# Causal attention in an adaLN block: nine probability transposes a head instead of twelve, with live rows of one query tile copied over masked rows of the other

## The chip, the cores and the metric

The kernel runs on the 8 cores of one Trainium2 chip. Every core computes its own share and no core talks to another. The time is that of the slowest core, in device microseconds; a run's profile is that of its slowest core. The engines are called as in the profile: PE is TensorE (PEld its weight loads), DVE is VectorE, ACT is ScalarE, POOL is GpSimd and SP is SyncE, which issues the DMAs.

## The reference, cut to what matters

```python
h = _layernorm(x) * (1 + ca) + sa
q, k, v = h @ Wq + bq, h @ Wk + bk, h @ Wv + bv     # 16 heads of 128, x is [2, 1024, 256]
q, k = apply_rotary(pos, q * scale), apply_rotary(pos, k)
sim = einsum('bhid,bhjd->bhij', q, k)
sim = where(causal, -max, sim)                      # key j > query i is masked
out = einsum('bhij,bhjd->bhid', softmax(sim), v)
x = x + ga * (out @ Wo + bo)
...                                                 # a second layernorm and a small mixture of experts
```

## The kernel before, in words

Each core takes one of the two batch rows and 256 of its 1024 queries: of every block of 128 tokens, the 32 whose place modulo 4 is the core's number. The queries form two tiles of 128 rows. Tile 0 (early) holds the core's queries of token blocks 0 to 3 and sees the first 512 keys; tile 1 (late) holds those of blocks 4 to 7 and sees all 1024. A tile therefore has four groups of 32 rows, one group to a block, and a group is masked for the key blocks behind its own.

All products are made in three passes of a high and a low half (`PASSES`), so most results leave PSUM twice: ACT writes the high half (`..._hi`), and then DVE subtracts it from the same PSUM bank and writes the low half (`..._lo`).

For a head h the steps are: `keys` and `queries` (PE), rotation (`keys_rotate`, `queries_rotate` on DVE, the swap of halves by DMA, the sums by `add_keys` on POOL and `queries_add` on DVE), their halves (`keys_hi`, `queries_hi` on ACT, `lo_keys` on POOL, `queries_lo` on DVE), `score` (PE, 6 matmuls of 512 keys for the late tile and 3 for the early one), `maximum` (DVE: adds the mask and writes the shifted scores into `probs`), `exponential` (ACT), `turn_probs` (PE: 128x128 transposes of `probs` into PSUM in three turns of four: the early tile's 4 key blocks, the late tile's first 4 and its last 4), `probs_hi` (ACT) and `probs_lo` (DVE). After an odd head, `gather` multiplies the transposed probabilities of both heads of a pair with the tokens `h_tok`, 48 matmuls for the 2 halves of the channels and the 8 key blocks; `gathered_hi`/`gathered_lo` evict the result, and `values` and `project` of that pair follow inside the next pair, with `values_hi`/`values_lo` between them and `accumulate` (DVE) behind.

Each engine's program is an order written out by hand: an engine runs its list from the front and waits at semaphores (`exp_done`, `pt_hi`, `pt_lo`, `t_ready`, `max_done`), so whatever stands behind a waiting instruction waits too. The loop over heads works two heads ahead on keys and queries; an even and the following odd head make one pair. Heads 14 and 15 have an order of their own at the end. The line numbers in the profile are those of the functions below, since each helper records its operation on one line; the scores, the transposes and the evictions of the probabilities are L447, L465, L684 and L906, the gather is L481, the rotation of keys L892, the maximum L882, `queries_add` L925 and `queries_lo` L929.

## Time and profile before

| | |
|---|---|
| runs (slowest core) | 246.3 and 247.24 us, median 246.77 us |
| the profiled execution's own time | 245.48 us |
| span of its slowest core (core 6) | 243.7 us; the other cores 237.9 to 242.0 us |
| PE, PEld busy | 225.2 us (92%), 198.6 us (82%) |
| DVE, POOL, ACT busy | 194.3 us (80%), 156.0 us (64%), 132.6 us (54%) |

Times are from the start of the span on core 6. The own time of the profiled execution holds the span and some 1.8 us around it. Matmuls overlap, so the length of one matmul is longer than what it adds; what a group adds is read from the start of one row to the start of the next. On DVE and ACT, too, a row without a wait starts some 0.07 to 0.1 us before the one ahead of it ends.

### The profile page before, as it was taken

How to read it: one execution, taken by the hardware profiler on the slowest of the kernel's cores; microseconds unless marked ns; L12 is line 12 of the kernel's file. 1: busy time of each engine (PE TensorE's matmuls, PEld its weight loads, DVE VectorE, ACT ScalarE, POOL GpSimd, SP SyncE). 2: the span in 40 equal slices, each digit the busy share in tenths (PEclk: the TensorE clock that was granted, in tenths of full speed). 3: DMA queues.
4: the chain of work that ended last, by engine and by line, in shares of the span. 5: the costliest groups of instructions: out<-in, count | busy, mean ns of one | idle time of the engine just before them, and what ended most of it. 6: DMA issues, size and time to landing. Idle time of an engine off the chain costs nothing. (4 is left out here: it accounts for less than half of the span.)

```text
span 243.7 us, 4088 instructions; the slowest of 8 cores (237.9 to 243.7 us)
## 1 busy us (share of the span) xinstructions
PE 225.2 (92%) x1340; PEld 198.6 (82%) x1340; DVE 194.3 (80%) x342; ACT 132.6 (54%) x266; POOL 156.0 (64%) x139
## 2 busy tenths in 40 slices
PE   6399689999899999999999999699999999999984
PEld 4397578698789998999899989588898888889872
DVE  3466887999999299939983999989977996893573
ACT  5158538653765386438644854345637465772441
POOL 2041624697976986798779879975679746858100
PEclk9659979999999999999999999979999999999999
DMA  4899425573046605451544153402720272110001
GB/s 116 230 226 297 115 67 130 129 212 115 0 114 171 189 7 136 123 148 26 140 108 121 40 147 83 120 0 59 193 54 0 63 189 54 44 44 0 3 1 43
DMA packets 22213, 24.72 MB, mean 101 GB/s; under 512 B 3904, under 2 KB 16688, under 8 KB 22192
## 3 DMA queue, kind: packets, MB, share of 16 engines
q1 hardware_dynamic: 22048, 24.46, 38.0%
q8 instruction: 11, 0.18, 0.3%
q14 instruction: 10, 0.08, 0.1%
q10 hardware_dynamic: 144, 0.00, 0.0%
HBM read 13.70 MB, written 0.26 MB: 57 GB/s over the span
## 5 line engine op out<-in xcount | busy, mean ns | idle before, releaser
L249 POOL TENSOR_TENSOR turn<-turn,swapped 128x512 f32<-128x512 f32 x31 | 40.8, 1317 | 20.6 <-DMA swapped<-turn 20.5
L254 POOL TENSOR_TENSOR kT_lo<-turn,kT_hi 128x512 fp32r<-128x512 f32 x29 | 39.3, 1365 | 13.6 <-ACT kT_hi L691 13.0
L892 DVE SCALAR_TENSOR_TENSOR turn<-work,bk_t,rot_k 128x1024 f32<-128x1024 f32 x32 | 40.7, 1272 | 2.5 <-DMA rot_q<-in_rot_q 1.8
L679 ACT ACTIVATE probs<-probs,neg_max 128x512 f32<-128x512 f32 (+1 forms) x32 | 30.0, 936 | 21.2 <-DVE neg_max L882 20.9
L882 DVE CUSTOM_DVE_ANT_0 probs<-scores,mask_t 128x512 f32<-128x512 f32 (+1 forms) x32 | 29.5, 947 | 4.9 <-PE scores L447 4.8
L911 DVE TENSOR_TENSOR gT_lo<-work,gT_hi 128x512 fp32r<-128x512 f32 x15 | 10.1, 687 | 19.7 <-ACT gT_hi L701 19.7
L481 PE MATMUL work<-pT_early_hi,h_tok_hi 128*128 128x512 f32 (+1 forms) x64 | 23.2, 363 | 0.4 <-DVE pT_early_lo L906 0.4
L701 ACT ACTIVATE gT_hi<-work 128x512 fp32r<-128x512 f32 x15 | 9.0, 598 | 26.7 <-PE work L481 26.7
L447 PE MATMUL scores<-kT_hi,qT_lo 128*128 128x512 f32 x48 | 19.9, 414 | 3.6 <-DVE qT_lo L929 3.6
L481 PE MATMUL work<-pT_early_hi,h_tok_lo 128*128 128x512 f32 (+1 forms) x64 | 22.6, 352 | 0.0
L481 PE MATMUL work<-pT_early_lo,h_tok_hi 128*128 128x512 f32 (+1 forms) x64 | 22.5, 352 | 0.0
L447 PE MATMUL scores<-kT_hi,qT_hi 128*128 128x512 f32 x48 | 20.4, 425 | 2.3 <-ACT qT_hi L697 1.7
L1159 POOL TENSOR_TENSOR wk_lo<-wk_raw,wk_hi 128x512 fp32r<-128x512 f32 x8 | 10.4, 1295 | 18.0 <-ACT wk_hi L652 18.0
L906 DVE TENSOR_TENSOR pT_early_lo<-turned,pT_early_hi 128x512 fp32r<-128x512 f32 x32 | 21.1, 677 | 0.5 <-ACT pT_early_hi L684 0.3
L684 ACT ACTIVATE pT_early_hi<-turned 128x512 fp32r<-128x512 f32 x32 | 18.7, 589 | 5.0 <-PE turned L465 5.0
L411 PE MATMUL work<-hT_hi,wk_hi 128*128 128x512 f32 x64 | 20.8, 407 | 0.1
L411 PE MATMUL work<-hT_lo,wk_hi 128*128 128x512 f32 x64 | 20.4, 400 | 0.0
L411 PE MATMUL work<-hT_hi,wk_lo 128*128 128x512 f32 x64 | 20.4, 400 | 0.0
L697 ACT ACTIVATE qT_hi<-turn_q 128x256 fp32r<-128x256 f32 x16 | 6.7, 416 | 24.0 <-DVE turn_q L925 24.0
L691 ACT ACTIVATE kT_hi<-turn 128x512 fp32r<-128x512 f32 x32 | 19.3, 622 | 0.8 <-DVE turn L249 0.8
L929 DVE TENSOR_TENSOR qT_lo<-turn_q,qT_hi 128x256 fp32r<-128x256 f32 x16 | 19.7, 1229 | 0.0
L465 PE MATMUL turned<-ident_t,probs 128*128 128x128 f32 x128 | 19.3, 275 | 0.2 <-ACT probs L679 0.2
(183 smaller groups left out, 645.2 us busy)
## 6 DMA issues: line engine op xcount, KB each, us to landing
swapped<-turn SPq DMA_DIRECT2D x64, 128.0 KB, 2.3
wk_raw<-in_L_attn_Wk SPq DMA_DIRECT2D x8, 256.0 KB, 2.8
wq_raw<-in_L_attn_Wq SPq DMA_DIRECT2D x8, 256.0 KB, 3.7
swapped_q<-turn_q SPq DMA_DIRECT2D x32, 64.0 KB, 2.0
wv_raw<-in_L_attn_Wv SPq DMA_DIRECT2D x8, 256.0 KB, 2.9
wo_raw<-in_L_attn_Wo SPq DMA_DIRECT2D x8, 256.0 KB, 3.1
swapped<-in_x SPq DMA_DIRECT2D x4, 256.0 KB, 5.9
wmod_late<-in_L_wmod SPq DMA_DIRECT2D x2, 512.0 KB, 10.7
```

The source lines that it names most:

```text
L249: engine.tensor_tensor(k_turned(h % 2, c), k_turned(h % 2, c), swapped[:, h % 2, c, :], ALU.add).then_inc(k_added, 1)
L254: engine.tensor_tensor(kT[1][:, h % 2, at], k_turned(h % 2, c), kT[0][:, h % 2, at], ALU.subtract).then_inc(k_lo, 1)
L411: mm = nc.tensor.matmul(out_ps[:, :], weight_at("k", x, h, kc, slice(e * DH, (e + 1) * DH)), hT[z][:, kc, c * CH:(c + 1) * CH], start=n == ...
L447: mm = nc.tensor.matmul(scores[t][:, c * CH:(c + 1) * CH], qT[x][:, h % 2, t * P:(t + 1) * P], kT[z][:, h % 2, c * CH:(c + 1) * CH], start ...
L465: mm = nc.tensor.transpose(out_ps[:, j * P:(j + 1) * P], probs[:, at:at + P], ident[:, :])
L481: mm = nc.tensor.matmul(out_ps[:, :, at:OWN], h_tok[x][:, j, k * P:(k + 1) * P], seen, start=j == 0 and n == 0, stop=j == JB - 1 and n == 2)
L679: nc.scalar.activation(prob_tile(t), prob_tile(t), ACT.Exp, bias=neg_max[:, h % 2, t:t + 1], scale=-1.0, accum_out=row_sum[:, h % 2, t:t + ...
L691: nc.scalar.activation(kT[0][:, h % 2, c * CH:(c + 1) * CH], k_turned(h % 2, c), ACT.Copy).then_inc(k_hi, 1)
L882: nc.vector.tensor_tensor_reduce(out=prob_tile(t), in0=scores[t][:, :], in1=mask[:, N - TILE_KEYS[t]:N], scale=-1.0, scalar=BIG, op0=ALU.a ...
L892: nc.vector.scalar_tensor_tensor(out=turn[:, h % 2, c], in0=src, scalar=bk[:, h:h + 1], in1=rot_k[:, :, c * CH:(c + 1) * CH], op0=ALU.add, ...
L906: nc.vector.tensor_tensor(pt_place(1, h, i), turn_bank(h, i)[:, :].rearrange("p (j x) -> p j x", x=P), pt_place(0, h, i), ALU.subtract).th ...
L929: nc.vector.tensor_tensor(qT[1][:, h % 2, :], turn_q[:, h % 2, 0, :], qT[0][:, h % 2, :], ALU.subtract).then_inc(q_lo, 1)
```

## The change

The first 512 tokens are laid out with their four blocks in reverse order (`BLOCKS`), so that row group g of the early tile sees the key blocks g to 3, while row group g of the late tile sees its blocks 0 to 4 + g. The masked blocks of the late tile (5 to 7 and fewer) and the live ones of the early tile in blocks 0 to 2 are then complementary: three copies of 32 rows (384, 256 and 128 columns) put the early rows into the late tile's masked places (`merge_tiles`), and 8 transposes of the late tile and one of the early tile's block 3 carry everything. The three turns are three transposes each. ACT copies in heads 0, 2, ..., 12, DVE in the odd heads and in head 14. The late tile is scored, maximised and exponentiated first. The last turn waits for the copies and stands behind `keys(h + 2, 1)`. Each gather takes key blocks 3 and 4 first (`GATHER_FIRST`, which need turn 1) and the other six after that (`GATHER_REST`, which need all three turns). The evictions of the probabilities have 384 columns instead of 512. The mask has a part for each tile (`mask_first`, `mask_last`), one more load at the start. The scores bank is no longer used for transposes, and the part from head 14 on has a new order.

```diff
-TURNS = ((0, 0), (1, 0), (1, GT))
+TURNS = (((1, 0), (1, 1), (1, 2)), ((1, 3), (0, 3), (1, 4)), ((1, 5), (1, 6), (1, 7)))
+GATHER_FIRST, GATHER_REST = (3, 4), (0, 1, 2, 5, 6, 7)
...
             def turn_probs(h, i):
-                t, j0 = TURNS[i]
-                pe.wait_ge(exp_done, QT * h + t + 1)
...
+                if i == 0:
+                    pe.wait_ge(exp_done, nth(h, 1))
+                    if h >= 1:
+                        pe.wait_ge(pt_lo, turn_count(h - 1, 2))
+                elif i == 1:
+                    pe.wait_ge(exp_done, QT * (h + 1))
+                    if h >= 1:
+                        pe.wait_ge(pt_lo, turn_count(h - 1, 1))
+                else:
+                    pe.wait_ge(merged, h + 1)
...
+                        pe.wait_ge(pt_lo, turn_count(h, 0))
...
+            def merge_tiles(h):
+                act.wait_ge(exp_done, QT * (h + 1))
+                for g in range(MERGED):
+                    rows = slice(g * OWN_IN_BLOCK, (g + 1) * OWN_IN_BLOCK)
+                    last = nc.scalar.activation(prob_tile(1)[rows, (JB - MERGED + g) * P:N],
+                                                prob_tile(0)[rows, g * P:MERGED * P], ACT.Copy)
+                last.then_inc(merged, 1)
...
+            def merge_tiles(h):
+                dve.wait_ge(exp_done, QT * (h + 1))
+                for g in range(MERGED):
+                    rows = slice(g * OWN_IN_BLOCK, (g + 1) * OWN_IN_BLOCK)
+                    last = nc.vector.tensor_reduce(prob_tile(1)[rows, (JB - MERGED + g) * P:N],
+                                                   prob_tile(0)[rows, g * P:MERGED * P].unsqueeze(2), AX.X, ALU.max)
+                last.then_inc(merged, 1)
```

The odd heads on DVE, from the rotation of the next pair's first keys (`turn<-work2`) on: `y` is `accumulate`, `turn_q<-work0` is `queries_rotate`. Before:

```order
L892 SCALAR_TENSOR_TENSOR turn<-work2,bk_t,rot_k 128x1024
L906 TENSOR_TENSOR pT_early_lo<-turned0,pT_early_hi 128x4x128
L900 SCALAR_TENSOR_TENSOR turn_q<-work0,bq_t,rot_q 128x512
L906 TENSOR_TENSOR pT_early_lo<-turned1,pT_early_hi 128x4x128
L906 TENSOR_TENSOR pT_late_lo<-scores0,pT_late_hi 128x512
L936 RECIPROCAL inv_sum<-row_sum 128x2
L947 SCALAR_TENSOR_TENSOR y<-work1,inv_sum,y 128x256 x2
L925 TENSOR_TENSOR turn_q<-turn_q,swapped_q 128x256
L892 SCALAR_TENSOR_TENSOR turn<-work2,bk_t,rot_k 128x1024
L929 TENSOR_TENSOR qT_lo<-turn_q,qT_hi 128x256
```

The same place on DVE after the change:

```order
L930 SCALAR_TENSOR_TENSOR turn<-work2,bk_t,rot_k 128x1024
L952 TENSOR_REDUCE probs<-probs 32x384
L952 TENSOR_REDUCE probs<-probs 32x256
L952 TENSOR_REDUCE probs<-probs 32x128
L944 TENSOR_TENSOR pT_lo<-turned0,pT_hi 128x3x128
L938 SCALAR_TENSOR_TENSOR turn_q<-work0,bq_t,rot_q 128x512
L944 TENSOR_TENSOR pT_lo<-turned1,pT_hi 128x384
L983 RECIPROCAL inv_sum<-row_sum 128x2
L994 SCALAR_TENSOR_TENSOR y<-work1,inv_sum,y 128x256 x2
L930 SCALAR_TENSOR_TENSOR turn<-work2,bk_t,rot_k 128x1024
L944 TENSOR_TENSOR pT_lo<-turned0,pT_hi 128x3x128
L972 TENSOR_TENSOR turn_q<-turn_q,swapped_q 128x256
```

The three copies have come in ahead of the evictions, and the third eviction has moved behind `accumulate` and the second rotation of keys, with `queries_add` and `queries_lo` behind it.

In the even heads on ACT, from the first exponential on (`oT_hi` is `values_hi`). Before:

```order
L679 ACTIVATE probs,row_sum<-probs,neg_max 128x512
L710 ACTIVATE oT_hi<-work2 128x256
L679 ACTIVATE probs,row_sum<-probs,neg_max 128x1024
L684 ACTIVATE pT_early_hi<-turned0 128x4x128
L684 ACTIVATE pT_early_hi<-turned1 128x4x128
L710 ACTIVATE oT_hi<-work1 128x256
L684 ACTIVATE pT_late_hi<-scores0 128x512
```

The same place on ACT after the change:

```order
L700 ACTIVATE probs,row_sum<-probs,neg_max 128x1024
L740 ACTIVATE oT_hi<-work2 128x256
L700 ACTIVATE probs,row_sum<-probs,neg_max 128x512
L714 ACTIVATE pT_hi<-turned0 128x3x128
L708 ACTIVATE probs<-probs 32x384
L708 ACTIVATE probs<-probs 32x256
L708 ACTIVATE probs<-probs 32x128
L740 ACTIVATE oT_hi<-work1 128x256
L714 ACTIVATE pT_hi<-turned1 128x384
L714 ACTIVATE pT_hi<-turned0 128x3x128
```

The first `values_hi` now stands behind the longer exponential, and the second behind the three copies.

The last two heads on DVE, from `values_lo(12)` or the evictions around it on (`oT_lo<-work0`). Before:

```order
L921 TENSOR_TENSOR oT_lo<-work0,oT_hi 128x256
L906 TENSOR_TENSOR pT_early_lo<-turned1,pT_early_hi 128x4x128
L936 RECIPROCAL inv_sum<-row_sum 128x2
L921 TENSOR_TENSOR oT_lo<-work1,oT_hi 128x256
L906 TENSOR_TENSOR pT_early_lo<-turned0,pT_early_hi 128x4x128
L906 TENSOR_TENSOR pT_early_lo<-turned1,pT_early_hi 128x4x128
L906 TENSOR_TENSOR pT_late_lo<-scores0,pT_late_hi 128x512
```

The same place on DVE after the change:

```order
L968 TENSOR_TENSOR oT_lo<-work0,oT_hi 128x256
L952 TENSOR_REDUCE probs<-probs 32x384
L952 TENSOR_REDUCE probs<-probs 32x256
L952 TENSOR_REDUCE probs<-probs 32x128
L983 RECIPROCAL inv_sum<-row_sum 128x2
L968 TENSOR_TENSOR oT_lo<-work1,oT_hi 128x256
L944 TENSOR_TENSOR pT_lo<-turned0,pT_hi 128x3x128
L944 TENSOR_TENSOR pT_lo<-turned1,pT_hi 128x384
L994 SCALAR_TENSOR_TENSOR y<-work2,inv_sum,y 128x256 x2
L994 SCALAR_TENSOR_TENSOR y<-work0,inv_sum,y 128x256 x2
L944 TENSOR_TENSOR pT_lo<-turned0,pT_hi 128x3x128
```

Head 15's copies have come in ahead of `values_lo(13)`, and its third eviction stands behind two `accumulate`. On PE that head's third turn now stands alone between `GATHER_FIRST` and `GATHER_REST`, and `project(12)` ahead of its first turn.

## Rows read from the trace of the kernel before

**Rows 1.** Stretches between first score matmuls; columns: length, busy us, clock, DMA.
```profile
58.40:83.77 25.37, 24.24 (x153) 21.48 (x152) 21.43 (x37) 13.88 (x28) 20.91 (x17) 1.00 0.40 102
...
107.67:131.58 23.91, 23.91 (x152) 21.63 (x152) 19.12 (x34) 13.89 (x28) 19.32 (x16) 1.00 0.38 101
...
155.50:183.42 27.92, 25.74 (x152) 22.81 (x152) 24.37 (x36) 14.11 (x28) 19.26 (x16) 0.94 0.26 67
```

**Rows 2.** PE in time order, heads 8 to 10; columns: start, length, what, [wait].
```profile
135.83 0.60 PE L465 MATMUL turned<-ident_t,probs 128*128 128x128 f32 x4
136.18 0.37 PE L498 MATMUL work<-gT_hi,wv_hi 128*128 128x256 f32 x1
...
148.29 0.39 PE L481 MATMUL work<-pT_early_hi,h_tok_hi 128*128 128x512 f32 x1
...
158.16 0.78 PE L447 MATMUL scores<-kT_hi,qT_lo 128*128 128x512 f32 x1 [2.18 <-DVE qT_lo L929]
```

**Rows 3.** DVE in time order, heads 8 and 9.
```profile
132.42 0.69 DVE L911 TENSOR_TENSOR gT_lo<-work,gT_hi 128x512 fp32r<-128x512 f32 x1 [2.96 <-ACT gT_hi L701]
133.03 0.58 DVE L925 TENSOR_TENSOR turn_q<-turn_q,swapped_q 128x256 f32<-128x256 f32 x1
...
134.14 1.22 DVE L882 CUSTOM_DVE_ANT_0 probs<-scores,mask_t 128x1024 f32<-128x1024 f32 x1
...
147.45 0.68 DVE L906 TENSOR_TENSOR pT_late_lo<-scores,pT_late_hi 128x512 fp32r<-128x512 f32 x1
...
148.12 0.85 DVE L947 SCALAR_TENSOR_TENSOR y<-work,inv_sum,y 128x256 f32<-128x256 f32 x2
...
149.69 1.27 DVE L892 SCALAR_TENSOR_TENSOR turn<-work,bk_t,rot_k 128x1024 f32<-128x1024 f32 x1
150.88 7.22 DVE L929 TENSOR_TENSOR qT_lo<-turn_q,qT_hi 128x256 fp32r<-128x256 f32 x1
```

**Rows 4.** ACT in time order, head 8.
```profile
134.98 0.36 ACT L710 ACTIVATE oT_hi<-work 128x256 fp32r<-128x256 f32 x1
135.40 1.15 ACT L679 ACTIVATE probs<-probs,neg_max 128x1024 f32<-128x1024 f32 x1
```

**Rows 5.** Groups by line and shape; columns: busy us, mean ns of one.
```profile
L906 DVE TENSOR_TENSOR pT_early_lo<-turned,pT_early_hi 128x512 fp32r<-128x512 f32 x32 | 21.1, 677 | 0.5 <-ACT pT_early_hi L684 0.3
...
L691 ACT ACTIVATE kT_hi<-turn 128x512 fp32r<-128x512 f32 x32 | 19.3, 622 | 0.8 <-DVE turn L249 0.8
...
L921 DVE TENSOR_TENSOR oT_lo<-work,oT_hi 128x256 fp32r<-128x256 f32 x16 | 6.6, 413 | 1.2 <-ACT oT_hi L710 1.2
...
L866 DVE TENSOR_SCALAR gate_sign<-mod 128x512 f32<-128x512 f32 x1 | 1.5, 1496 | 0.0
...
L1137 DVE TENSOR_REDUCE turn<-turn 128x12 f32<-128x72 f32 x1 | 0.2, 229 | 0.0
```

**Rows 6.** POOL in time order, heads 8 and 9.
```profile
132.03 1.30 POOL L1173 TENSOR_TENSOR wo_raw<-wo_raw,mod 128x512 f32<-128x512 f32 x1
...
150.33 2.54 POOL L254 TENSOR_TENSOR kT_lo<-turn,kT_hi 128x512 fp32r<-128x512 f32 x2
...
156.56 1.25 POOL L1173 TENSOR_TENSOR wo_raw<-wo_raw,mod 128x512 f32<-128x512 f32 x1
```

**Rows 7.** PE in time order, the last three heads.
```profile
203.97 0.48 PE L447 MATMUL scores<-kT_hi,qT_hi 128*128 128x512 f32 x1
...
209.68 1.09 PE L465 MATMUL turned<-ident_t,probs 128*128 128x128 f32 x8
...
226.14 0.36 PE L498 MATMUL work<-gT_hi,wv_hi 128*128 128x256 f32 x1
```

**Rows 8.** PE, ACT and DVE in time order, heads 0 and 1.
```profile
39.45 0.60 PE L465 MATMUL turned<-ident_t,probs 128*128 128x128 f32 x4
...
40.61 0.19 ACT L679 ACTIVATION_READ_ACCUMULATOR probs<-probs,neg_max 128x1 f32 x1
...
50.80 0.68 DVE L906 TENSOR_TENSOR pT_late_lo<-scores,pT_late_hi 128x512 fp32r<-128x512 f32 x1
```

More of the change, by code:

```diff
@@ L573, in _ @@
                     keys(h + 2, 1)
+                    turn_probs(h, 2)
                     for k in range(KC):
-                        gather(h // 2, k)
+                        gather(h // 2, k, GATHER_FIRST)
+                    for k in range(KC):
+                        gather(h // 2, k, GATHER_REST)
                         if (h, k) == (HEADS - 3, 0):
-                            for t in range(QT):
-                                score(h + 1, t)
+                            score(h + 1, 1)
+                            score(h + 1, 0)
             h = HEADS - 2
@@ L780, in _ @@
             split_hi("o", h // 2 - 1)
+            exponential(h + 1, 1)
+            values_hi(h - 2)
             exponential(h + 1, 0)
[L782 to L783 removed]
             values_hi(h - 1)
[L785 to L786 removed]
+            probs_hi(h + 1, 0)
+            probs_hi(h + 1, 1)
             split_hi("v", h // 2)
+            probs_hi(h + 1, 2)
             split_hi("o", h // 2)
@@ L1259, in shape_constants @@
 def shape_constants(r):
-    order, own = token_order(r), np.arange(r, N, SHARE)
-    masked = np.where(order[None, :CH] > own[:P, None], np.float32(-BIG), np.float32(0.0))
-    return {"rot_k": rotation(order, 1.0), "rot_q": rotation(own, SCALE), "mask": masked, "ident": np.eye(P, dtype=np.float32)}
+    order, own = token_order(r), own_order(r)
+    first, last = (np.where(order[None, t * CH:(t + 1) * CH] > own[t * P:(t + 1) * P, None], np.float32(-BIG), np.float32(0.0))
+                   for t in range(QT))
+    return {"rot_k": rotation(order, 1.0), "rot_q": rotation(own, SCALE), "mask_first": first, "mask_last": last, "ident": np.eye(P, dtype=np.float32)}
 def laid_out(name, a):
```

190 lines of the change are left out of this document (105 added, 85 removed).

## The prediction

> **What bounds the kernel now.** The views were read from the coarse to the fine: the stretches of one pair of heads first, then each engine in time order inside one pair, then the groups by shape for the prices.
>
> In the stretches PE is busy in all 23.91 us of a regular pair, while DVE is busy in 19.12 and POOL in 19.32 [rows 1]. Of the five pairs from head 2 to head 11 two are longer: heads 2 and 3 (25.37) and heads 10 and 11 (27.92) [rows 1]. PE sets the time, but DVE is close behind, and the time order shows how close. The pair of heads 8 and 9 starts its scores at 131.58. DVE starts on the last gather result at 132.42 and then runs without a gap: the last low half of head 9's probabilities stands at 147.45 and the next row starts at 148.12 [rows 3]. PE starts the gather at 148.29 [rows 2]. So the chain of DVE, 15.70 us from 132.42 to 148.12, is almost as long as what PE does beside it. It is a loop: gather, eviction, maximum, exponential, transposes, evictions, gather. DVE has its slack only inside the 7.21 us of the gather (148.29 to 155.50, where the next pair starts [rows 1, 2]).
>
> One stall of PE is at the door of the pair 10/11: it waits 2.18 us for `queries_lo` of head 10 [rows 2], which sits 7.22 us on DVE [rows 3], from 150.88 to 158.1, while POOL runs from 150.33 to 157.81 without a pause [rows 6]. PE's clock then falls (0.94 over that pair), and the pair is 4.0 us longer than a regular one [rows 1].
>
> **What the change takes from PE.** Four transposes take 0.35 us from start to start (135.83 to 136.18) [rows 2], so one is worth 0.09 and the 48 that go are worth 4.2 us, 0.5 a pair. That is all that PE can win from them; the 0.60 in the row is a length with its overlap. The gather has the same columns as before.
>
> **What it does to DVE in a pair.** An eviction of 512 columns takes 677 ns and one of 256 takes 413 [rows 5]: 1.03 ns a column and 149 fixed. At 384 it is 545, so six evictions give back 6 x 0.13 = 0.8. The three copies of an odd head have no row on DVE. The nearest is the TENSOR_REDUCE of 72 columns with 229 ns [rows 5], which the same formula gives as 223; for 384, 256 and 128 columns it makes 0.54 + 0.41 + 0.28 = 1.24, or 1.03 if each overlaps the one ahead by 0.07 as the rows do. I take 1.15.
>
> The move costs more than the copies. The last low half (turn 2) now stands behind `accumulate` and the second rotation of keys. These take 0.8 (the pair of instructions at 148.12) and 1.19 (149.69 to 150.88) [rows 3], and what was behind the gather's need is ahead of it. From the start of the pair, the last low half then lands at 0.84 (gather end to DVE) + 15.70 + 0.8 + 1.2 + 1.15 - 0.8 + 0.15 (its own end and the hop) = 19.0 us.
>
> To that come waits inside DVE's list. In even heads `values_hi` stood behind the short exponential (134.98) and now stands behind the long one of 1.15 [rows 4], so `values_lo` waits 0.1 to 0.7; the second `values_hi` stands behind ACT's three copies, which are worth 1.5 times a 512-column copy of 622 ns less fixed parts [rows 5], 0.95 us, and its `values_lo` waits some 0.3. I add 0.6 (0 to 1.1): 19.6 us.
>
> `GATHER_FIRST` has a third of the gather's columns and is done by then. `GATHER_REST` needs that last low half, and has two thirds of 7.21, 4.8, plus the short matmuls' share: 5.0. The pair is 19.6 + 5.0 = 24.6 us, where PE alone would need 23.4.
>
> Then `queries_add` of the even head, now ahead of the long maximum on the loop. Before, it started at 133.03 and ran 0.58 [rows 3], past the end of POOL's `wo_raw` at 133.33 [rows 6]. POOL's run of five operations (lo_keys, two sums, wv_lo, wo_raw) now starts later against the gather's end, since `keys_hi` waits behind `queries_hi` for a later `queries_add`: by 1.4 us. If the run again holds `queries_add` until `wo_raw` ends, the loop gets 0.6 more. I take half, 0.3: **24.9 us a pair, 1.0 more than before** (0.2 to 1.7).
>
> By the Trainium skill ("SBUF — State Buffer", Who interferes with whom) a DVE instruction with two SBUF inputs contends with a GpSimd instruction that reads SBUF, while `tensor_reduce` never contends on trn2. The 7.22 us row agrees with the first half. The second bears on the copies: a TENSOR_SCALAR within SBUF took 1.50 us for 512 columns [rows 5] and so can be held; if the copies were held alike, each odd head would lose another 0.8 or more, some 6 us in all, and by that page they are not. By the same skill ("VectorE: DVE Perf Modes", Two Vector instructions with no wait between them) an instruction that starts in another group of 32 partitions than the one ahead is held until that ends; the copies start at rows 0, 32 and 64, so they would cost 1.24 and not 1.03, which makes the sum 0.8 higher or 1.1 lower than with the 1.15 taken, over nine heads. No row here shows it.
>
> **The stall that goes.** `queries_lo` in odd heads now follows `queries_add` directly, and ACT's `keys_hi`, which starts POOL's run, stands behind `queries_hi`. So POOL has run out of work when `queries_add` and `queries_lo` come, and the 7.22 us row should be gone. The pair 10/11 then goes from 27.92 to 24.9: -3.0 (-3.9 to -2.3).
>
> **The start.** The first transposes are now those of the late tile, whose exponential ends at 40.80, where PE stood ready at 39.45 [rows 8]; of these 1.4 us all but 0.2 was idle time before the scores of head 1 anyway. In head 1 the last low half ended at 51.48 [rows 8]; a rotation of keys (1.2), `queries_add` (0.5), the copies (1.15) and the third eviction of head 0 (0.5) now come ahead of it, less three evictions' 0.4: 54.4, and 5.0 of gather behind it end at 59.5 instead of 58.40. Start: +1.3 (0.5 to 1.9).
>
> **The end.** From the scores of head 14 (203.97) to the end of the last gather (226.14) it took 22.2 us [rows 7]. The scores now start 1.6 later, being behind half of a later `GATHER_REST`. Behind them is one chain: scores 1.7, both maxima with one eviction between 2.4, the short exponential behind the long one 1.3, copies 1.25, turn 0.4, scores of 15 1.7, maxima 1.8, three evictions 1.4, `values_lo` 0.4, copies 1.25, `values_lo` 0.4, two evictions 1.3, `GATHER_FIRST` 2.4, third turn with both of its evictions 1.6 with nothing on PE beside it, `GATHER_REST` 5.0: 24.3. That is +2.1, with the shift +3.7. `queries_lo` of head 15 may wait for POOL's `wo_raw` for another 1.9; with a quarter of it, +4.2 (2.0 to 6.0).
>
> **Sum.** Start +1.3; heads 2 and 3 +0.6 (their stretch has a wait of its own now); three regular pairs +3.0; the pair 10/11 -3.0; end +4.2: **+6.1**. On the profiled execution's own 245.48 that is 251.6; the median of the runs, 246.77, lies 1.3 above it, so 252.9.
>
> **The rivals.**
>
> DVE is in time and PE stays the bound (faster). The place is the start of `GATHER_REST`: PE would be there 18.5 us into a pair, DVE by my sum without any wait at 19.0. It needs copies of 0.7 us and no waits. Then PE gives back 4.2, the stall 4.0, and the end costs 2.0: 240.6. For it speaks that PE has no wait in regular pairs now; against it, that DVE has no gap in 15.7 us either.
>
> Break-even: no waits inside DVE's list, no `queries_add` behind POOL, an end at its low price: +0.5 for the start, 0.2 a pair, -3.8, +2.0, about -0.5 to +2: 246 to 249.
>
> The holds: `queries_add` costs its 0.6 in each pair, `queries_lo` of head 15 waits out POOL, and PE's clock falls in the idle places of the end as it does in the pair 10/11 now: 256 to 260.
>
> That the transposes are not saved can't be: PE's list has nine a head.
>
> **How the numbers follow.** Forecast (250 to 256) 0.58, PE-bound 0.13, break-even 0.17, holds 0.12. A difference under 2%, 4.9 us, is about what a measurement of this kernel can't tell from none. Of the forecast some 0.16 lies below 251.7. Slower by over 2%: 0.42 + 0.12 = 0.54; within: 0.17 + 0.16 = 0.33; faster: 0.13. The range leaves out the PE-bound case and takes in the low ends of the terms (start 0.5, pairs 0.2 each, stall -3.9, end 2.0: 245.5 on the median's scale) and their high ends without the clock: 258.5.
>
> **What would show it.** Right: stretches of a regular pair of 24.6 to 25.5 us with PE waiting at the second part of the gather for DVE's third eviction; no `queries_lo` over 2 us in odd heads; the pair 10/11 like the others; three copies on DVE near 1.2 us; 24 us from the scores of head 14 to the end of the last gather. Wrong: PE without waits in regular pairs at 23.4 us, or copies far from 1.2.

## The result, and the profile after the change

The changed kernel takes 262.89 us (262.1 to 263.59, 11 runs) against 246.84 us of the kernel before, run beside it: a ratio of 1.0646 with a 95% interval of 1.0622 to 1.067. It is slower, as forecast, but by 16 us and not by 6, and outside the range. The profiled execution took 263.32 us, with a span of 261.5 us on core 6 (253.8 to 261.5 over the cores). Many executions of the experiments had cores whose clock was lowered from the start; these cores and executions are left out of all numbers below, and a run in which none is left has no kernel time.

The time order of TensorE (PE) on each of the eight cores gives the length of each stretch, from one head's first score matmul to another's. Means over the cores, in us:

| stretch | before | after | difference | forecast |
|---|---|---|---|---|
| up to the first scores | 28.13 | 29.91 | +1.8 | |
| heads 0 and 1 | 27.14 | 30.32 | +3.2 | +1.3 with the line above |
| heads 2 and 3 | 25.54 | 26.55 | +1.0 | +0.6 |
| the pairs 4/5, 6/7, 8/9, each | 24.03 | 26.13 | +2.1 | +1.0 |
| heads 10 and 11 | 27.17 | 26.14 | -1.0 | -3.0 |
| heads 12 and 13 | 20.72 | 23.52 | +2.8 | |
| head 14 | 7.00 | 7.05 | 0 | |
| head 15 to the last gather matmul | 15.06 | 19.32 | +4.3 | +4.2 with the two lines above |
| the rest | 17.79 | 17.70 | -0.1 | 0 |

These differences add up to 18.3 us, and they are those of one execution of each kernel. The spans of all executions differ by 17.2 us in their means over the cores (258.2 against 241.0), and the slowest cores by 16.

The stretches of core 6 that answer to [rows 1], and the stretch from the scores of head 14 to the end of the last gather:

```profile
62.31:88.79 26.48, 24.42 (x147) 20.74 (x146) 21.70 (x39) 14.69 (x31) 19.30 (x17) 1.00 0.43 101
114.91:141.04 26.13, 24.19 (x146) 20.83 (x146) 20.49 (x37) 14.72 (x31) 18.89 (x16) 1.00 0.40 97
167.15:193.61 26.46, 24.19 (x146) 20.81 (x146) 20.83 (x37) 14.71 (x31) 19.20 (x17) 1.00 0.31 73
217.13:243.89 26.76, 22.12 (x129) 19.17 (x128) 16.50 (x34) 11.73 (x25) 16.09 (x13) 0.94 0.06 21
229.00:235.00 6.00, 4.10 (x20) 3.84 (x20) 4.68 (x13) 3.21 (x9) 1.60 (x2) 0.72 0.14 45
```

In a regular pair PE was busy in all of 23.91 us; now it is idle for 1.9 of 26.13. All pairs are alike, the one of heads 10 and 11 too. PE in time order in the pair of heads 6 and 7 shows where it waits:

```profile
114.91 0.48 PE L452 MATMUL scores<-kT_hi,qT_hi 128*128 128x512 f32 x1
...
120.05 0.55 PE L476 MATMUL turned<-ident_t,probs 128*128 128x128 f32 x3 [0.75 <-ACT probs L700]
...
126.75 0.36 PE L523 MATMUL work<-wo_hi,oT_hi 128*128 128x256 f32 x1 [0.58 <-issue]
...
133.42 0.47 PE L494 MATMUL work<-pT_hi,h_tok_hi 128*128 128x512 f32 x1 [0.54 <-DVE pT_lo L944]
...
135.83 0.41 PE L494 MATMUL work<-pT_hi,h_tok_hi 128*128 128x320 f32 x1
```

There are three waits over 0.5 us: at the first turn of the even head, at the first projection of the odd head, and at `GATHER_FIRST`. `GATHER_REST` starts 20.9 us into the pair, just behind the end of the third low half (135.77 in the rows below). VectorE (DVE) in the same pair, which answers to [rows 3]:

```profile
116.35 1.23 DVE L972 TENSOR_TENSOR turn_q<-turn_q,swapped_q 128x256 f32<-128x256 f32 x1
117.50 1.21 DVE L919 CUSTOM_DVE_ANT_0 probs<-scores,mask_t 128x1024 f32<-128x1024 f32 x1
...
122.94 0.42 DVE L968 TENSOR_TENSOR oT_lo<-work,oT_hi 128x256 fp32r<-128x256 f32 x1 [0.56 <-ACT oT_hi L740]
...
129.12 1.28 DVE L930 SCALAR_TENSOR_TENSOR turn<-work,bk_t,rot_k 128x1024 f32<-128x1024 f32 x1 [0.32 <-PE work L418]
130.32 1.24 DVE L952 TENSOR_REDUCE probs<-probs 32x384 f32<-32x384 f32 x3
131.59 0.56 DVE L944 TENSOR_TENSOR pT_lo<-turned,pT_hi 128x384 fp32r<-128x384 f32 x1
...
134.04 1.27 DVE L930 SCALAR_TENSOR_TENSOR turn<-work,bk_t,rot_k 128x1024 f32<-128x1024 f32 x1
135.23 0.54 DVE L944 TENSOR_TENSOR pT_lo<-turned,pT_hi 128x384 fp32r<-128x384 f32 x1
135.69 0.41 DVE L972 TENSOR_TENSOR turn_q<-turn_q,swapped_q 128x256 f32<-128x256 f32 x1
136.59 0.42 DVE L976 TENSOR_TENSOR qT_lo<-turn_q,qT_hi 128x256 fp32r<-128x256 f32 x1 [0.48 <-ACT qT_hi L727]
```

`queries_add` takes 1.23 us ahead of the maximum and 0.41 at 135.69; the copies take 1.24; the last low half stands behind the second rotation of keys; and `queries_lo` of the odd head, 7.22 us in [rows 3], takes 0.42. GpSimd (POOL) there, beside [rows 6]:

```profile
116.00 1.29 POOL L1227 TENSOR_TENSOR wo_raw<-wo_raw,mod 128x512 f32<-128x512 f32 x1
...
125.36 1.29 POOL L1213 TENSOR_TENSOR wo_lo<-wo_raw,wo_hi 128x512 fp32r<-128x512 f32 x1 [2.83 <-ACT wo_hi L673]
...
130.37 1.28 POOL L1213 TENSOR_TENSOR wq_lo<-wq_raw,wq_hi 128x512 fp32r<-128x512 f32 x1
131.62 1.28 POOL L260 TENSOR_TENSOR kT_lo<-turn,kT_hi 128x512 fp32r<-128x512 f32 x1
```

And ScalarE (ACT) in the even head, beside [rows 4]:

```profile
121.25 1.25 ACT L708 ACTIVATE probs<-probs 32x384 f32<-32x384 f32 x3
...
124.13 0.49 ACT L714 ACTIVATE pT_hi<-turned 128x384 fp32r<-128x384 f32 x1 [0.84 <-PE turned L476]
124.65 0.64 ACT L673 ACTIVATE wo_hi<-wo_raw 128x512 fp32r<-128x512 f32 x1
```

POOL's `wo_lo`, the low half of the output weights, waits 2.83 us for ACT's `wo_hi`, and that stands behind the third eviction, which waits for the third turn. `wo_hi` starts 9.7 us into the pair. In the kernel before it followed the third eviction too, but only 7.3 us into the pair that starts at 131.58:

```profile
138.86 0.65 ACT L652 ACTIVATE wo_hi<-wo_raw 128x512 fp32r<-128x512 f32 x1
```

In the changed kernel `wo_lo` ends at 126.65, and PE's projection, whose wait the profile puts down to no one, starts at 126.75.

The groups that answer to [rows 5]; first the evictions, from the profile page (busy us, mean ns of one, idle before):

```profile
L714 ACT ACTIVATE pT_hi<-turned 128x384 fp32r<-128x384 f32 x47 | 22.8, 487 | 27.9 <-PE turned L476 27.7
L944 DVE TENSOR_TENSOR pT_lo<-turned,pT_hi 128x384 fp32r<-128x384 f32 x47 | 25.7, 551 | 4.0 <-ACT pT_hi L714 3.7
```

The copies on DVE, by shape, whose three means make 1.22 us:

```profile
L952 DVE TENSOR_REDUCE probs<-probs 32x384 f32<-32x384 f32 x9 | 4.8, 532 | 1.3 <-ACT probs L700 1.3
L952 DVE TENSOR_REDUCE probs<-probs 32x256 f32<-32x256 f32 x9 | 3.7, 408 | 0.1
L952 DVE TENSOR_REDUCE probs<-probs 32x128 f32<-32x128 f32 x9 | 2.5, 277 | 0.1
```

And those on ACT, with 1.23:

```profile
L708 ACT ACTIVATE probs<-probs 32x384 f32<-32x384 f32 x7 | 3.5, 507 | 0.0
L708 ACT ACTIVATE probs<-probs 32x256 f32<-32x256 f32 x7 | 2.9, 417 | 0.1
L708 ACT ACTIVATE probs<-probs 32x128 f32<-32x128 f32 x7 | 2.1, 307 | 0.1
```

PE at the end, all its waits from the scores of head 14 on, where [rows 7] showed a chain of 22.2 us:

```profile
222.58 0.55 PE L476 MATMUL turned<-ident_t,probs 128*128 128x128 f32 x3 [0.26 <-ACT probs L700]
223.86 0.55 PE L476 MATMUL work<-ident_t,probs 128*128 128x128 f32 x3 [0.74 <-DVE probs L952]
226.42 0.50 PE L452 MATMUL scores<-kT_lo,qT_hi 128*128 128x512 f32 x1 [0.48 <-DVE kT_lo L260]
230.95 0.35 PE L523 MATMUL work<-wo_hi,oT_hi 128*128 128x256 f32 x1 [1.90 <-DVE oT_lo L968]
238.66 0.41 PE L494 MATMUL work<-pT_hi,h_tok_hi 128*128 128x320 f32 x1 [1.17 <-DVE pT_lo L944]
```

Together 4.6 us. The longest, at `project(12)`, is that for `values_lo(12)`, which stands behind both maxima and three evictions on DVE. DVE there, with what stands ahead of the first maximum and with the wait for the first evictions of head 15:

```profile
224.60 1.76 DVE L260 TENSOR_TENSOR kT_lo<-turn,kT_hi 128x512 fp32r<-128x512 f32 x1
226.29 0.68 DVE L958 TENSOR_TENSOR gT_lo<-work,gT_hi 128x512 fp32r<-128x512 f32 x1
226.96 1.23 DVE L919 CUSTOM_DVE_ANT_0 probs<-scores,mask_t 128x1024 f32<-128x1024 f32 x1
...
233.47 1.20 DVE L944 TENSOR_TENSOR pT_lo<-turned,pT_hi 128x384 fp32r<-128x384 f32 x2 [1.00 <-ACT pT_hi L714]
```

### The profile page after: what moved, and what is told of

Same layout as the page of the kernel before. It is cut to its first block and busy times, and to the rows that moved or that the text cites. A ratio compares the mean times of both kernels' runs of the same rounds, so it can differ in the third digit from the quotient of the medians.

```text
span 261.5 us, 4036 instructions; the slowest of 8 cores (253.8 to 261.5 us)
## 1 busy us (share of the span) xinstructions
PE 226.9 (87%) x1292; PEld 192.2 (73%) x1292; DVE 194.8 (74%) x369; ACT 137.3 (53%) x287; POOL 152.9 (58%) x139
## 5 line engine op out<-in xcount | busy, mean ns | idle before, releaser
L494 PE MATMUL work<-pT_hi,h_tok_hi 128*128 128x512 f32 (+7 forms) x128 | 41.0, 321 | 4.8 <-DVE pT_lo L944 4.5
L494 PE MATMUL work<-pT_hi,h_tok_lo 128*128 128x512 f32 (+7 forms) x128 | 40.3, 315 | 0.0
L494 PE MATMUL work<-pT_lo,h_tok_hi 128*128 128x512 f32 (+7 forms) x128 | 40.3, 315 | 0.0
L714 ACT ACTIVATE pT_hi<-turned 128x384 fp32r<-128x384 f32 x47 | 22.8, 487 | 27.9 <-PE turned L476 27.7
L919 DVE CUSTOM_DVE_ANT_0 probs<-scores,mask_t 128x512 f32<-128x512 f32 (+1 forms) x32 | 29.4, 949 | 5.6 <-PE scores L452 5.5
L494 PEld LDWEIGHTS work<-pT_hi,h_tok_hi 128*128 128x128 f32 x128 | 24.2, 189 | 9.2 <-DVE turn_q L938 4.5
L944 DVE TENSOR_TENSOR pT_lo<-turned,pT_hi 128x384 fp32r<-128x384 f32 x47 | 25.7, 551 | 4.0 <-ACT pT_hi L714 3.7
L958 DVE TENSOR_TENSOR gT_lo<-work,gT_hi 128x512 fp32r<-128x512 f32 x15 | 10.3, 690 | 24.3 <-ACT gT_hi L731 24.2
L476 PEld LDWEIGHTS turned<-ident_t,probs 128*128 128x128 f32 x141 | 17.2, 143 | 14.0 <-ACT probs L700 10.3
L494 PEld LDWEIGHTS work<-pT_lo,h_tok_hi 128*128 128x128 f32 x128 | 24.3, 190 | 1.0
L494 PEld LDWEIGHTS work<-pT_hi,h_tok_lo 128*128 128x128 f32 x128 | 24.3, 189 | 1.0
L1213 POOL TENSOR_TENSOR wk_lo<-wk_raw,wk_hi 128x512 fp32r<-128x512 f32 x8 | 10.3, 1294 | 19.8 <-ACT wk_hi L673 19.8
L731 ACT ACTIVATE gT_hi<-work 128x512 fp32r<-128x512 f32 x15 | 8.9, 596 | 24.3 <-PE work L494 24.3
L1213 POOL TENSOR_TENSOR wo_lo<-wo_raw,wo_hi 128x512 fp32r<-128x512 f32 x8 | 10.3, 1289 | 18.3 <-ACT wo_hi L673 18.3
```

The source lines that it names most:

```text
L476: mm = nc.tensor.transpose(out_ps[:, n * P:(n + 1) * P], probs[:, at:at + P], ident[:, :])
L494: mm = nc.tensor.matmul(out_ps[:, :, late:to], h_tok[x][:, j, k * P:(k + 1) * P], seen, start=j == GATHER_FIRST[0] and n == 0, stop=j == G ...
L714: nc.scalar.activation(pt_place(0, h, i), turn_bank(h, i).rearrange("p (j x) -> p j x", x=P), ACT.Copy).then_inc(pt_hi, 1)
L919: nc.vector.tensor_tensor_reduce(out=prob_tile(t), in0=scores[t][:, :], in1=mask[:, PROB_AT[t]:PROB_AT[t] + TILE_KEYS[t]], scale=-1.0, sca ...
L944: nc.vector.tensor_tensor(pt_place(1, h, i), turn_bank(h, i).rearrange("p (j x) -> p j x", x=P), pt_place(0, h, i), ALU.subtract).then_inc ...
L1213: nc.gpsimd.tensor_tensor(w[n][1][:, g], raw[n][:], w[n][0][:, g], ALU.subtract).then_inc(w_lo[n], 1)
```

## The experiments

Two theories were set against each other. The VectorE theory: DVE works almost without a break from the first maximum of a pair to the last low half, and `GATHER_REST` follows that; PE's waits are its shadow. The TensorE theory: each wait of PE is a cost of its own. The table holds medians over the cores of each profiled execution; the spans are means over the cores of all executions, the last column is the slowest core.

| run | head 1 | pairs 4 to 9 | pair 10/11 | heads 12, 13 | 15 to last gather matmul | span | kernel |
|---|---|---|---|---|---|---|---|
| before | 14.51 | 23.98 | 26.63 | 20.68 | 15.05 | 241.0 | 244.8 to 248.8 |
| after | 16.48 | 26.12 | 26.20 | 23.52 | 19.56 | 258.2 | 262.1 to 263.6 |
| e1_o_first | 16.49 | 25.73 | 25.80 | 23.12 | 19.16 | 255.4 | 260.0 |
| e2_merge_act | 16.22 | 24.85 | 24.58 | 22.24 | 18.76 | 249.3 | 254.9 |
| e3_qadd_early | 16.49 | 25.22 | 25.20 | 22.59 | 18.75 | 253.3 | 257.4, 259.0 |
| e4_mask_late | 16.50 | 26.13 | 26.12 | 23.53 | 19.16 | 255.5 | 258.6, 261.0 |
| e5_copies_behind | 16.49 | 26.13 | 26.11 | 23.54 | 19.56 | 257.0 | - |
| s1_load | 14.52 | 23.92 | 27.91 | 20.68 | 15.07 | 242.7 | - |
| b1_order | 14.68 | 24.41 | 24.47 | 20.77 | 15.51 | 239.7 | 245.3 |
| b2_order_copies | 16.07 | 25.69 | 25.69 | 22.03 | 15.62 | 248.0 | 252.0, 252.5 |
| c1_all | 16.28 | 23.88 | 23.88 | 21.29 | 19.16 | 243.8 | 249.2, 249.2 |
| c2_all_end | 16.27 | 23.88 | 23.89 | 21.29 | 16.42 | 240.3 | 244.7 to 245.8 |
| c3 (two runs) | 15.98 | 23.52 | 23.52 | 20.93 | 16.42 | 240.5 | 244.3 |
| c4_best | 16.25 | 23.52 | 23.53 | 20.93 | 16.40 | 238.0 | 241.4 to 242.9 |
| m1_twelve | 15.98 | 24.06 | 24.06 | 21.47 | 16.52 | 243.6 | 247.2 |
| n1_no_copies | 14.80 | 23.53 | 23.52 | 20.93 | 17.14 | 240.0 | 243.6 to 246.7 |

**The regular pair, one edit at a time.** The output weights' split ahead of the third eviction:

```diff
                     probs_hi(h, 1)
+                    for n, pair in due(SPLIT, h):
+                        split_hi(n, pair)
                     probs_hi(h, 2)
...
```

> The changed kernel with one move on ScalarE: in even heads the high half of the output weights is split ahead of the third probability eviction, as it stood before the change. Two theories. VectorE theory: in a pair VectorE works without a break from the first maximum to the last low half, the second part of the gather follows that, and TensorE's waits in between are only its shadow; the 0.57 us that TensorE waits at the first projection of an odd head then goes, but VectorE gets only the 0.32 us back that it waited for the keys: the regular pair 26.13 to about 25.8, the kernel 262.9 to about 261 (260 to 262.9). TensorE theory: each wait on TensorE is a cost of its own; the wait and its restart, 0.7 us in each of six odd heads, go whole: the kernel to about 258.7 (257.5 to 259.9).

The wait at the projection is gone, that at the gather stays (0.55), and the pair is 25.73: 0.40 shorter, near the VectorE theory's 0.32 and far from 0.7. The one time, 260.0, lies between the two forecasts.

The copies of odd heads on ACT:

```diff
                     probs_hi(h, 1)
                     if h >= 1:
+                        merge_tiles(h)
                         probs_hi(h, 2)
...
                     keys_rotate(h + 2, 0)
-                    merge_tiles(h)
```

> The changed kernel with the row copies of the odd heads from 1 to 13 on ScalarE too, behind its second eviction; VectorE copies in the last head alone. VectorE theory: 1.24 us leave its unbroken run in each odd head, so the wait ahead of the gather's first part and the gap ahead of its second part go, and the pair falls by about 0.8 to 1.2, to 24.9 to 25.3; with head 1 seven times that: the kernel to about 256 (254.5 to 257.5). Rival: the copies only move to an engine that is then the late one (the third eviction of the odd head stands behind them on ScalarE), the second part of the gather waits for it instead, and the kernel stays within 1.5 us of 262.9.

The pair is 24.85, 1.28 shorter, and the wait at the gather is gone. That is the whole length of the copies: in odd heads DVE has no room for them.

The odd head's `queries_add`, from the start of the even head to the end of the odd one before:

```diff
-                if early:
-                    queries_add(h + 1)
                 maximum(h, 1)
...
                     if h > 1:
                         queries_add(h + 1)
+                    if h + 2 < HEADS - 1:
+                        queries_add(h + 2)
                     queries_lo(h + 1)
```

> The changed kernel with the addition of the odd head's queries taken from the start of the even head, where it stands ahead of the maxima and lasts 1.23 us beside GpSimd, to the end of the odd head before, where VectorE waits for the gather. VectorE theory: the first maximum starts when its scores end, some 1.0 us sooner, and all of VectorE's run with it: each of six pairs 1.0 us shorter, the kernel to about 257 (256 to 258.5). TensorE theory: only the 0.75 us wait ahead of the first turn of the even head and its restart go, 0.9 in each of six: about 257.5. Rival: the swapped queries land too late for the new place, the low half of the next queries waits behind the addition, and the next scores wait: no gain or a loss, 262 to 266.

The pair is 25.22, 0.91 shorter, and the wait ahead of the first turn is gone. Both theories gave about that, so this run does not tell them apart.

ACT's copies of even heads behind `values_hi(h - 1)` and `probs_hi(h, 1)`:

```diff
                     probs_hi(h, 0)
-                    merge_tiles(h)
                     values_hi(h - 1)
                     probs_hi(h, 1)
+                    merge_tiles(h)
                     probs_hi(h, 2)
```

> The changed kernel with one move on ScalarE: in even heads the row copies stand behind the eviction of the values and the second probability eviction, no longer ahead of both. VectorE theory: the 0.56 us that VectorE waits for the values' high half in each even head go, and all of its run with them: the regular pair 26.13 to about 25.6, the kernel 262.9 to 259 to 260. Rival: the third turn then waits for the copies and nothing is gained: a pair of 26.0 to 26.3.

The pair stays at 26.13. The rival's number came, but not for its reason, since PE does not wait for the copies. DVE in the pair of heads 6 and 7 on core 0, where `values_lo` waits no longer:

```profile
114.63 0.42 DVE L968 TENSOR_TENSOR oT_lo<-work,oT_hi 128x256 fp32r<-128x256 f32 x1
...
117.85 1.23 DVE L919 CUSTOM_DVE_ANT_0 probs<-scores,mask_t 128x1024 f32<-128x1024 f32 x1 [0.43 <-PE scores L452]
...
121.44 1.28 DVE L930 SCALAR_TENSOR_TENSOR turn<-work,bk_t,rot_k 128x1024 f32<-128x1024 f32 x1 [0.49 <-PE work L418]
```

What DVE gains, it loses again waiting for the odd head's scores. So the VectorE theory is true of the odd head only. In the even head the path goes from the scores over `queries_add`, the maximum and the exponential to the first turn, and from there along PE's list to the scores of the odd head.

**The start.** The second mask's load behind the first swaps:

```diff
-            sp.dma_start(mask[:, N:N + CH], dram["mask_last"]).then_inc(mask_in, 16)
...
+                if h == -2:
+                    sp.dma_start(mask[:, N:N + CH], dram["mask_last"]).then_inc(mask_last_in, 16)
...
```

> The changed kernel with the second mask tile loaded behind the first three swaps instead of ahead of the second pair's weights. Theory of the start: the added 256 KB stand in a queue that is busy to about 27 us, ahead of the swaps that the first scores need, and cost about 1 to 1.7 us there: the first scores of the median core from 30.7 us to about 29.3, the kernel to about 261.5 (260.9 to 262.2). Rival: the first scores spread by 4 us over the cores in both kernels and the later start is chance or has another cause: no change, 262.9 within 0.5.

The cores are 2.7 us shorter, more than expected, with head 1 and all later stretches as they were. The same load added to the kernel before:

```diff
             sp.dma_start(mask[:, N - CH:N], dram["mask"]).then_inc(mask_in, 16)
+            sp.dma_start(spare[:, :], dram["mask"]).then_inc(mask_in, 16)
...
```

> The kernel before with one thing added: the mask is loaded a second time, into a tile that nobody reads, at the place where the changed kernel loads its second mask, and the same two engines wait for it. Theory of the start: these 256 KB alone make the start late; with the load there, head 1 started at 42.4 to 44.6 us in the median core of five kernels, without it at 39.8 to 42.0: about 3 us more, the kernel 249 to 250.5 in place of 246.8. Rival: the late start comes from the other orders of rows and tiles in the changed kernel: no change, 246 to 247.5.

The spans are 1.7 us longer, half of what was expected. The load is a cause of the late start. Whether it is all of it stays open, since the first scores spread over some 4 us among the cores; and in the one profile of s1_load the pair 10/11 is longer as well (27.91 against 26.63), which the load does not explain.

**Parts of the change in the kernel before.** The order alone (odd heads):

```diff
                     turn_probs(h, 1)
-                    turn_probs(h, 2)
                     if pair_done:
                         project(h - 2)
                     keys(h + 2, 1)
+                    turn_probs(h, 2)
...
                     probs_lo(h, 1)
-                    probs_lo(h, 2)
                     inverse(h)
                     if pair_done:
                         accumulate(h - 2)
-                    queries_add(h + 1)
                     keys_rotate(h + 2, 1)
+                    probs_lo(h, 2)
+                    queries_add(h + 1)
                     queries_lo(h + 1)
```

> The kernel before with one part of the change alone: in odd heads the third turn stands behind the keys on TensorE, and its low half behind the second accumulation and the key rotation on VectorE. VectorE theory: the kernel before has room for it, since the first half of the gather (2.3 us) needs only the first two turns: the low half lands at about the time at which the gather's fifth block wants it, the pair of 23.9 us grows by 0 to 0.3 and the kernel stays at 246 to 249. Rival: the 2.1 us that now stand ahead of the last low half are paid in every odd head: pairs of 25.5 to 26, the kernel 256 to 260.

The pair grows by 0.4, the pair 10/11 falls by 2.2, and the spans are 1.3 us shorter than before. The order costs little as long as nothing is added to it. With three copies more on DVE:

```diff
                     keys_rotate(h + 2, 0)
+                    copies(h)
                     if pair_done:
...
```

> The same with three copies of 32 rows (384, 256 and 128 columns) added on VectorE in each odd head of the loop, behind the first key rotation, into a tile that nobody reads; it leaves the result alone. VectorE theory: the 1.24 us come on top where no room is left: the pair 0.8 to 1.3 longer than with the order alone, the kernel 252 to 258. Rival: the copies hide in the waits, and the kernel stays within 1.5 us of the order alone; then the changed kernel's loss lies in what ScalarE and GpSimd do, not in VectorE's run.

The pair is 25.69, 1.28 longer than with the order alone, head 1 is 1.4 longer and the spans 8.3. PE now waits 0.6 us at the gather.

**All edits together.** c1 has the four gains and, on ACT, the split of the output weights between second eviction and copies:

> The changed kernel with the four edits tried one by one (output weights split early, copies of odd heads on ScalarE, odd head's queries added a head early, second mask late) and, in even heads, ScalarE's copies behind its value eviction and second probability eviction. VectorE theory: the gains on a pair add up (0.41, 1.28 and 0.93 were measured one by one; the last edit frees up to 0.56) until TensorE's own work is left: a pair of 23.3 to 23.7 in place of 26.13, the kernel 241 to 246. Rival: another engine takes over on the way (ScalarE with the copies of every head, or a swap that lands late): a pair of 24.4 or more, the kernel 248 or more.

The pair is 23.88 and PE has no wait over 0.2 us in it. The kernel, 249.2, is still 3 us above what was expected, since head 1 and the end stay long. Then the end:

```diff
-            project(h - 2)
             turn_probs(h + 1, 0)
             turn_probs(h + 1, 1)
+            project(h - 2)
             project(h - 1)
-            for k in range(KC):
-                gather(h // 2, k, GATHER_FIRST)
+            gather(h // 2, 0, GATHER_FIRST)
             turn_probs(h + 1, 2)
+            gather(h // 2, 1, GATHER_FIRST)
...
```

> The same with the last head in another order: both its first turns ahead of both projections, its third turn between the two parts that start the gather, its copies on ScalarE, both low halves of the values together. By the waits of the changed kernel's end (1.90 us at the first projection, 1.17 ahead of the gather's second part) the end becomes 1.5 to 3 us shorter: 2.3 below the kernel without it, about 241. Rival: the third turn waits for ScalarE's copies in the middle of the gather and the end stays as it was, within 0.7 us.

The end is 2.7 shorter, 16.42, and the spans fall by 3.5. Some 0.4 of the 2.7 is PE's clock: in c1_all it fell at the end on four of the eight cores, and there the stretch is 0.8 longer than on the others (19.6 against 18.8); in c2_all_end it fell on none. Two moves more, tried twice (c3_best and c3_again):

> The kernel with all edits and the new end, and two small moves more: in even heads ScalarE's copies ahead of the split of the output weights (the third turn waits 0.29 us for them), in head 1 the addition of the next queries behind the third low half (it lasts 1.43 us beside GpSimd there and holds the gather's second part). By those rows 0.3 in each of seven even heads and 0.4 in head 1: about 2.4 below the 245.7 measured without them, 243.3 (242 to 245). Rival: TensorE is already the bound and the pair stays at 23.88: no change beside the 0.4, 245.3. Against the kernel before (246.8): 0.5 to 2% faster.

> The kernel with all edits once more, unchanged, for a time against the kernel before on another chip: by its stages (pair 23.53 against 23.90, head 1 1.5 longer, the end 1.6 longer, the pair of heads 10 and 11 3.1 shorter) 1 to 3 us below the kernel before, 244 to 246 against 246.8.

The pair falls to 23.52, as much below 26.12 as e1, e2 and e3 gave together (2.59). But the cores are no shorter than in c2, because heads 2 and 3 took 27 us. DVE there, on core 6 of the first of the two runs (L919 is the last step of the gate rows):

```profile
53.29 1.15 DVE L980 TENSOR_TENSOR turn_q<-turn_q,swapped_q 128x256 f32<-128x256 f32 x1 [1.47 <-DMA swapped_q<-turn_q]
...
59.94 0.69 DVE L919 TENSOR_TENSOR mod<-mod,gate_sign 128x512 f32<-128x512 f32 x1
60.67 1.29 DVE L966 TENSOR_TENSOR gT_lo<-work,gT_hi 128x512 fp32r<-128x512 f32 x2
```

And PE there:

```profile
62.10 0.36 PE L513 MATMUL work<-gT_hi,wv_hi 128*128 128x256 f32 x1 [2.37 <-DVE gT_lo L966]
```

`queries_add(3)`, which e3's edit put into head 1, waits for its swap ahead of the gate rows. It does so in c2_all_end too (1.74 us on core 6), but here the rows behind it last longer (`queries_lo` 1.49 us against 0.41), the last gate row ends 3.2 us behind the first scores of head 2 instead of 2.3, and the gather's low halves follow it. With that one addition behind the gate rows, and head 1 otherwise as in c2:

> The kernel with all edits and the new end, ScalarE's copies of even heads ahead of the split of the output weights (as in the run that gave the pair 23.53), and head 1 as it was, with the addition of head 3's queries behind the five steps on the gate rows: in that run VectorE waited 1.47 us there for the swap, the gate rows came late and the first values waited 2.37 us for VectorE. By these rows: the pair 23.53, the pair of heads 2 and 3 at 23.6 to 24.6 in place of 25.4 to 27.7; the cores 2 to 4 us shorter than with the new end alone, and the kernel 242 to 244 against 246.8 before (ratio 0.98 to 0.99). Rival: the gate rows, lengthened beside GpSimd, still end behind the first gather: the pair of heads 2 and 3 stays at 25.4 and the kernel at 244 to 245.

It takes 242.7 us at the median of four executions, a ratio to the kernel before of 0.9848 with an interval of 0.978 to 0.9915: faster than both kernels, though it stays open whether by 2%. Heads 2 and 3 take 24.8 in the mean, less than in c2_all_end but more than expected. The comparison is not one of transposes alone: b1_order, with twelve of them, already has spans 1.3 shorter than the kernel before, so c4_best is 1.7 below that, and a kernel of twelve transposes with all its waits removed was not run. Two regular pairs on core 0, without an idle moment of PE:

```profile
84.99:108.53 23.54, 23.54 (x147) 20.77 (x146) 18.22 (x34) 15.67 (x34) 19.32 (x17) 1.00 0.43 110
108.53:132.05 23.52, 23.52 (x146) 20.77 (x146) 17.91 (x34) 15.68 (x34) 18.97 (x16) 1.00 0.39 101
```

**What transposes and copies are worth there.** c3 with a fourth transpose in each turn:

```diff
...
+                nc.tensor.transpose(whole[:, len(TURNS[i]) * P:CH], probs[:, again:again + P], ident[:, :])
                 for n, (t, j) in enumerate(TURNS[i]):
```

> The same with a fourth transpose in each turn, so twelve a head again; the added ones write a part of the bank that nobody reads, and the result is the same. It measures what the change saves where TensorE is the bound: 48 transposes of 0.087 us are 4.2 us, of which 0.5 in a pair: the pair 24.1 to 24.4 and the kernel 3 to 4.5 above the one without them. Rival: small waits for ScalarE's copies and evictions hide the added transposes, as the saved ones were hidden: less than 1.5 us.

The pair is 24.06: 0.54 more, 0.09 for each of six transposes, and the spans are 3.1 longer. And c3 without the copies:

```diff
-                    pe.wait_ge(merged, h + 1)
+                    pe.wait_ge(exp_done, QT * (h + 1))
...
```

> The kernel with all edits, with the row copies left out altogether (the third turn waits for the exponentials alone), so part of the computation is missing: it is to price what the copies still cost on ScalarE. Theory: in the pair nothing, since TensorE is the bound there (23.53 with the copies, 23.4 to 23.55 without); in head 1, where TensorE waited 0.34 us for them, 0.3 to 0.6, and in the last two heads 0.7 to 2 (0.74 us wait at the third turn of head 14). Head 1 then still takes 15.4 to 15.7 us against 14.5 before, since the late tile, now scored and turned first, needs its 1.15 us exponential ahead of the first turn. Rival: the copies are what is left of the loss: head 1 at 14.5 to 14.8.

Without them the pair is 23.53, so the copies on ACT cost nothing there. Head 1 falls by 1.18 to 14.80, more than expected: the rival was right, the copies and not the late tile's exponential are what is left there. Head 14 falls from 7.04 to 6.32, and the end takes the 0.7 back.

## Why the prediction was wrong

The direction was right, and so was the mechanism in the odd heads: DVE's list became the bound there, and nine transposes for twelve save 0.09 each, as [rows 2] said and m1_twelve measured. In the even heads the bound was not DVE's list but the path from the scores over `queries_add`, the maximum and the exponential to the first turn (e5_copies_behind). Three terms of the sum were too small, all on the same side, and two costs were not in it at all.

**The regular pair, "24.9 us a pair, 1.0 more than before".** It is 26.13. The last low half ends 20.9 us into the pair where 19.9 were summed, and `GATHER_REST` takes 5.2 where 5.0 were taken. The step that failed first is "I take half, 0.3". POOL's `wo_raw` ends 2.4 us into the pair (117.29), 1.75 before, and `queries_add` ends behind it in a regular pair: 1.23 us instead of 0.58, so the whole 0.6 came, and half of it is missing from the sum. The pair of heads 10 and 11 on core 1 shows what it costs: there the row took 0.45, and the pair 25.37. e3_qadd_early, which takes the whole row out of the path, gives 0.91 back. Another 0.4 is the output weights' split, which the prediction did not name: on ACT it follows the third eviction, so when the third turn moved behind the keys, `wo_hi`, POOL's `wo_lo` and the projection moved with it. e1_o_first gives it back. Of the prices in the sum, evictions of 384 columns took 551 ns against 545, DVE's copies 1.24 against 1.15, ACT's copies 1.25 against 0.95. With the 0.2 of `GATHER_REST` and the 0.1 of DVE's copies this makes some 1.0 of the missing 1.2; the rest is not separated.

Two more terms did not do what they stand for. Of the 0.6 for waits in DVE's list `values_lo` did wait 0.56, but e5_copies_behind shows that the pair is no shorter without this wait. And the two steps that moved ahead of the last low half, 2.0 in the sum, lengthened the pair by only 0.4 when they moved alone (b1_order), and by 1.7 with three copies beside them (b2_order_copies). Of the sign "PE waiting at the second part of the gather" the reason came, the wait did not: that part starts when the third low half ends, but PE's wait for DVE, 0.54, stands at the first part.

By the Trainium skill ("VectorE: DVE Perf Modes", Two Vector instructions with no wait between them) an instruction that starts in another group of 32 partitions than the one ahead is held until that one ends. The copies agree: the row of all three is 1.24 us long, and their means make 532 + 408 + 277 ns. By the Trainium skill ("SBUF — State Buffer", Who interferes with whom) `tensor_reduce` does not contend with GpSimd on trn2, and a DVE instruction with two SBUF inputs does where GpSimd reads SBUF. Both agree: the copies took 1.24 while POOL ran `wq_lo` at 130.37, and `queries_add` 1.23 beside `wo_raw` against 0.41 at 135.69, where POOL was idle.

**"Start: +1.3".** It was +5.0 in the means, and +3.9 on core 6, from whose 58.40 the forecast was reckoned. Of this the second mask's load is 1.7 (s1_load) to 2.7 (e4_mask_late). The prediction had no term for it, although the change's list of loads shows it. Head 1 is 2.0 longer. In n1_no_copies, where ACT makes the copies, 1.2 of such a lengthening goes with them. The rest lies ahead of the scores of head 1 and is not explained.

**"End +4.2".** It was 7.1. Heads 12 and 13 grew by 2.8, where the prediction let the scores of head 14 start 1.6 later, and the loop's edits bring them back to 20.93 (c4_best). From the scores of head 14 to the end of the last gather it took 26.8 us on core 6, where 24.3 were summed. Up to the scores of head 15 (224.17) the sum holds: 7.04 against 7.05. Then DVE came to the first maximum 1.1 us later than summed (226.96), behind the low half of the keys (1.76) and a gathered low half, and the two low halves of head 15 waited 1.00 for ACT's evictions, since PE's first turn stands behind `project(12)` and that behind `values_lo(12)`. c2_all_end, with the turns ahead of the projections and the copies on ACT, gives 2.7 of the end back. One part is PE's clock, for which only "the holds" allowed: behind the wait of 1.90 us the granted clock fell on five of the eight cores (0.72 from 229 to 235 on core 6, so a part of that stretch ran at 1.2 and not at 2.4 GHz). From head 15 to the last gather matmul these five took 19.6 to 19.8 us and the other three 18.8, though they had the same wait.

**"The stall that goes."** `queries_lo` of odd heads takes 0.42 and the pair 10/11 is like the others, as said. In the means the pair fell by 1.0 and not 3.0: 1.2 of the difference is the regular pair that was taken too short, and 0.8 that the forecast started from the 27.92 of core 6, one of three cores whose clock fell there, while the mean of the cores was 27.17. b1_order shows that the order alone removes the stall.

**The rivals.** "The holds" came nearest: it had `queries_add` at its full price and the fallen clock, at 256 to 260. It came near in part by luck, since it lacked the mask's load and the weights' split. "DVE is in time" asked for copies of 0.7 us and no waits; with the copies on ACT and the waits gone (c4_best) PE is the bound indeed, at 23.52 and not 23.4.

## What to carry to other kernels

When a step moves back in an engine's written order, follow what stands behind it on each engine that evicts for it, weights for a later step included; here a third eviction took the output weights with it. Price a small DVE operation that reads SBUF twice beside GpSimd at the whole wait, not at half of it: here to the end of `wo_raw` in the regular pairs, and in [rows 3, 6] through a run of six GpSimd instructions (7.22 us). Look for a place in the list where GpSimd is idle. And a saving on one engine that is paid on another with no room is a loss: with nine transposes the changed kernel lost 6.5%, of which the copies on VectorE made about half (8.9 of 17.2 us of span, e2_merge_act), and with all copies of the loop on ScalarE and the waits removed it won some 1.5%.
